# Sigmoid attention in nine pieces a quad, with the moves of the turned sums on GpSimd

## The edit

The two tiles of 256 columns become one (nine tiles of 512, two of them now holding parts of two key blocks each, with the accumulator's first write named by FIRST_TOUCH). The chunks of the next quad are spread: three go behind tiles 5, 6 and 8, the fourth behind tile 0 of its own quad, and TensorE's waits for copied chunks are placed by tile. The turned sums have two buffers. The moves and the residual of all quads but the last run on GpSimd; the last quad's stay on VectorE. The chunks of the first quad use the upper four banks, and its values are made behind its chunks instead of ahead of them.

```diff
@@ -479,20 +479,23 @@
 ROWS = PARTS * DH1
 
 
-CUTS = [[(0, 0, 512)], [(3, 384, 128), (1, 128, 384)], [(2, 256, 256)], [(0, 512, 512)], [(1, 512, 512)],
-        [(2, 512, 512)], [(3, 512, 512)], [(4, 512, 512)], [(7, 896, 128), (5, 640, 384)], [(6, 768, 256)]]
+CUTS = [[(0, 0, 512)], [(3, 384, 128), (1, 128, 384)], [(2, 256, 256), (0, 512, 256)], [(6, 768, 256), (0, 768, 256)],
+        [(1, 512, 512)], [(2, 512, 512)], [(3, 512, 512)], [(4, 512, 512)], [(7, 896, 128), (5, 640, 384)]]
 NT = len(CUTS)
-
-
-DIAGONALS = [0, 1, 2, 7, 8, 9]
+FIRST_TOUCH = [(0, 0, 512), (0, 512, 256)]
+
+
+DIAGONALS = {0: 1, 1: 2, 2: 1, 3: 1, 7: 1, 8: 2}
 LOW_HALF_DONE = 2
-HIGH_HALF_FIRST = 3
+HIGH_HALF_FIRST = 2
 RING1 = 6
 BEHIND = 2
 
 
-STACK_AT = {5: ("q", 0), 6: ("q", 1), 7: ("k", 0), 8: ("k", 1)}
-CHUNKS = [("q", 0), ("q", 1), ("k", 0), ("k", 1)]
+CHUNKS = [("q", 0), ("k", 0), ("q", 1), ("k", 1)]
+STACK_AHEAD_AT = {5: ("q", 0), 6: ("k", 0), 8: ("q", 1)}
+STACK_OWN_AT = {0: ("k", 1)}
+STACKED_BEFORE = {0: 2, 2: 3, 3: 4}
 MOVES = QUAD * QUAD
 
 
@@ -535,8 +538,8 @@
         k_act = in_work()
         rest = in_work()
 
-        squares = work[:, 0:T]
-        out_rows = work[:, T:T + NB * QUAD * DH1].rearrange("p (n j d) -> p n j d", n=NB, j=QUAD)
+        squares = [work[:, n * T:(n + 1) * T] for n in range(2)]
+        out_rows = work[:, 2 * T:2 * T + NB * QUAD * DH1].rearrange("p (n j d) -> p n j d", n=NB, j=QUAD)
         a = [z_t[:, n * 2 * T:(n + 1) * 2 * T].rearrange("p (j q) -> p j q", j=QUAD) for n in range(RING1)]
 
         w3 = sb("w3", [P, 3, P])
@@ -633,7 +636,28 @@
         def chunk_bank(s, chunk):
 
             n = CHUNKS.index(chunk)
-            return psum[:, n * HALF:(n + 1) * HALF] if s == 0 else acc[:, 0:HALF]
+            return psum[:, (4 + n) * HALF:(5 + n) * HALF] if s == 0 else acc[:, 0:HALF]
+
+        def move(eng, engine, s, n):
+
+            j, c = n // QUAD, n % QUAD
+            if n == 0:
+                eng.wait_ge(acc_read[0], s + 1)
+                eng.wait_ge(acc_read[1], s + 1)
+                if s > 0:
+                    eng.wait_ge(y3_ready, s)
+            elif engine is nc.gpsimd:
+                eng.wait_ge(rows_ready, s * MOVES + n)
+            engine.tensor_copy(out_rows[32 * c:32 * c + 32, :, j, :],
+                               squares[s % 2][32 * j:32 * j + 32, :].rearrange("p (n c d) -> p n c d", n=NB, c=QUAD)[:, :, c, 0:DH1]
+                               ).then_inc(rows_ready, 1)
+
+        def residual3(eng, engine, s):
+            eng.wait_ge(rows_ready, s * MOVES + MOVES)
+            b, h0 = s // (QUADS // B), s % (QUADS // B) * (QUAD * DH1)
+            x2_part, y3_part = (x[:, bass.ds(b * NB, NB), bass.ds(h0, QUAD * DH1)].rearrange("p n (j d) -> p n j d", j=QUAD)
+                                for x in (x2, y3))
+            engine.tensor_tensor(y3_part, out_rows, x2_part, ALU.add).then_inc(y3_ready, 1)
 
         @block.sync
         def _(sp):
@@ -658,6 +682,11 @@
                 nc.gpsimd.memset(values[n][:, :, :, :], 0.0).then_inc(values_zeroed, 1)
             pool.wait_ge(small_loaded, 16 * 5)
             last_part["gpsimd"](pool)
+            pool.wait_ge(last_part["setup_done"], 1)
+            for s in range(QUADS - 1):
+                for n in range(MOVES):
+                    move(pool, nc.gpsimd, s, n)
+                residual3(pool, nc.gpsimd, s)
 
         @block.tensor
         def _(pe):
@@ -746,6 +775,10 @@
 
             def scores(s, t):
 
+                if t in STACKED_BEFORE:
+                    pe.wait_ge(stack_ready, s * len(CHUNKS) + STACKED_BEFORE[t])
+                if tile_number(s, t) == 1:
+                    pe.wait_ge(stack_ready, len(CHUNKS))
                 for pair in range(2):
                     if unit_number(s, t, pair) >= SLOTS:
                         pe.wait_ge(attn_ready, unit_number(s, t, pair) - SLOTS + 1)
@@ -765,7 +798,7 @@
                 if t == 0:
                     pe.wait_ge(values_ready, s + 1)
                     pe.wait_ge(acc_read[0], s)
-                    pe.wait_ge(stack_ready, min(s + 1, QUADS) * len(CHUNKS))
+                    pe.wait_ge(stack_ready, (s + 1) * len(CHUNKS))
                 if t == HIGH_HALF_FIRST:
                     pe.wait_ge(acc_read[1], s)
                 n = tile_number(s, t)
@@ -776,7 +809,7 @@
                 for i, q0, width in CUTS[t]:
                     for j in range(QUAD):
                         m = pe.matmul(acc[32 * j:32 * j + 32, q0:q0 + width], values[s % 2][:, i, j, :],
-                                      a[n % RING1][:, j, col:col + width], start=(i == 0), stop=True, skip_group_check=True)
+                                      a[n % RING1][:, j, col:col + width], start=((i, q0, width) in FIRST_TOUCH), stop=True, skip_group_check=True)
                     col += width
                 m.then_inc(steps_done, 1)
 
@@ -785,14 +818,15 @@
             for chunk in CHUNKS:
                 stack(0, chunk)
             for s in range(QUADS):
-                pe.wait_ge(stack_ready, (s + 1) * len(CHUNKS))
                 for t in range(NT):
                     scores(s, t)
                     n = tile_number(s, t) - BEHIND
                     if n >= 0:
                         weigh(n // NT, n % NT)
-                    if t in STACK_AT and s < QUADS - 1:
-                        stack(s + 1, STACK_AT[t])
+                    if t in STACK_AHEAD_AT and s < QUADS - 1:
+                        stack(s + 1, STACK_AHEAD_AT[t])
+                    if t in STACK_OWN_AT and s > 0:
+                        stack(s, STACK_OWN_AT[t])
             for t in range(NT - BEHIND, NT):
                 weigh(QUADS - 1, t)
             last_part["tensor"](pe)
@@ -972,7 +1006,7 @@
 
             def mask(s, t):
 
-                n, count = tile_number(s, t), len(CUTS[t])
+                n, count = tile_number(s, t), DIAGONALS[t]
                 dve.wait_ge(attn_ready, 2 * n + 2)
                 diagonals = a[n % RING1][:, :, 0:count * P].rearrange("p j (c w) -> p j c w", c=count)
                 nc.vector.tensor_tensor(diagonals, diagonals,
@@ -991,29 +1025,10 @@
 
 
                 dve.wait_ge(steps_done, tile_number(s, NT - 1 if half else LOW_HALF_DONE) + 1)
-                if half == 0 and s > 0:
-                    dve.wait_ge(rows_ready, s * MOVES)
+                if half == 0 and s > 1:
+                    dve.wait_ge(rows_ready, (s - 1) * MOVES)
                 cut = slice(half * HALF, (half + 1) * HALF)
-                nc.vector.transpose(squares[:, cut], acc[:, cut]).then_inc(acc_read[half], 1)
-
-            def move(s, n):
-
-                j, c = n // QUAD, n % QUAD
-                if n == 0:
-                    dve.wait_ge(acc_read[0], s + 1)
-                    dve.wait_ge(acc_read[1], s + 1)
-                    if s > 0:
-                        dve.wait_ge(y3_ready, s)
-                nc.vector.tensor_copy(out_rows[32 * c:32 * c + 32, :, j, :],
-                                      squares[32 * j:32 * j + 32, :].rearrange("p (n c d) -> p n c d", n=NB, c=QUAD)[:, :, c, 0:DH1]
-                                      ).then_inc(rows_ready, 1)
-
-            def residual3(s):
-                dve.wait_ge(rows_ready, s * MOVES + MOVES)
-                b, h0 = s // (QUADS // B), s % (QUADS // B) * (QUAD * DH1)
-                x2_part, y3_part = (x[:, bass.ds(b * NB, NB), bass.ds(h0, QUAD * DH1)].rearrange("p n (j d) -> p n j d", j=QUAD)
-                                    for x in (x2, y3))
-                nc.vector.tensor_tensor(y3_part, out_rows, x2_part, ALU.add).then_inc(y3_ready, 1)
+                nc.vector.transpose(squares[s % 2][:, cut], acc[:, cut]).then_inc(acc_read[half], 1)
 
             def statistics3(g):
                 dve.wait_ge(y3_ready, (g // (GROUPS // B) + 1) * (QUADS // B))
@@ -1022,48 +1037,48 @@
             def apply3(g):
                 norm_apply(nc, dve, norm3, g, y3[:, rows(g), :], y3[:, rows(g), :], x3_ready)
 
-            def finish(s):
-
-                for n in range(MOVES):
-                    move(s, n)
-                residual3(s)
+            def next_stacked(s, chunk):
+                if s < QUADS - 1:
+                    stacked(s + 1, chunk)
+
+            def split_experts():
+                dve.wait_ge(experts_loaded, 16 * EXPERT_LOADS)
+                nc.vector.tensor_copy(experts["w1_hi"][:, :], experts["w1"][:, :]).then_inc(w1_high, 1)
+                dve.wait_ge(w1_high, 1)
+                nc.vector.tensor_tensor(experts["w1_lo"][:, :], experts["w1"][:, :],
+                                        experts["w1_hi"][:, :].bitcast(F32), ALU.subtract)
 
             dve.wait_ge(values_zeroed, 2)
-            prepare(0, 0)
             for chunk in CHUNKS:
                 stacked(0, chunk)
+            prepare(0, 0)
             for s in range(QUADS):
-                last = s == QUADS - 1
+                if s > 0:
+                    stacked(s, ("k", 1))
```

(32 more changed lines are left out.)

## The computation

```python
x_h = x.reshape(B, T, H, HD)                      # H = 16 heads of HD = 8
Q, K, V = x_h * sign(bv_q), x_h * sign(bv_k), x_h * sign(bv_v)
scores = einsum('bqhd,bkhd->bhqk', Q, K) * HD ** -0.5
attn = where(causal, sigmoid(scores * 4.0), 0.0)
out = einsum('bhqk,bkhd->bqhd', attn, V).reshape(B, T, D)
x = layernorm(x + out)
```

## Where the time went without the edit

| what | us |
|---|---|
| median of 3 runs | 673.25 (673.23 to 673.76) |
| profiled execution, its own time | 678.39 |
| span of the profiled execution | 676.5 |
| TensorE matmuls busy | 597.7 |
| ScalarE busy | 473.8 |
| VectorE busy | 453.3 |
| GpSimd busy | 55.7 |

### Profiler output for the unedited kernel

One profiled execution on the slowest core, in us unless ns is written; L12 is line 12 of the kernel. 1 busy time (PEld: TensorE's weight loads), 2 busy tenths in 40 slices (PEclk: granted clock), 3 DMA queues, 4 the chain that ended last, 5 costly groups with the idle time before them and its releaser, 6 DMA issues. The chain is left out here.

```text
span 676.5 us, 11945 instructions
## 1 busy us (share of the span) xinstructions
PE 597.7 (88%) x4331; PEld 351.9 (52%) x4331; DVE 453.3 (67%) x1364; ACT 473.8 (70%) x849; POOL 55.7 (8%) x143
## 2 busy tenths in 40 slices
PE   5799999999999999999888875788888888759995
PEld 4565556665566655555448864222222232238884
DVE  3666777667766667777642687465655655887887
ACT  4687877877877878778750455697877888834542
POOL 0111111111111111111121000000000000000000
PEclk9899999999999999999999797698988999959998
DMA  5000000000000000000004020000000000000000
GB/s 190 1 2 1 1 0 1 1 1 1 1 1 1 1 1 1 2 1 1 2 0 153 1 65 0 1 1 1 1 1 1 1 1 1 1 1 1 0 33 32
DMA packets 4442, 8.66 MB, mean 13 GB/s; under 512 B 896, under 2 KB 2976, under 8 KB 4128
## 3 DMA queue, kind: packets, MB, share of 16 engines
q1 hardware_dynamic: 4384, 7.90, 3.4%
HBM read 6.85 MB, written 1.05 MB: 12 GB/s over the span
## 5 line engine op out<-in xcount | busy, mean ns | idle before, releaser
L297 ACT ACTIVATE a_e<-a_e,a_min 128x1024 f32<-128x1024 f32 (+7 forms) x256 | 195.3, 765 | 37.8 <-DVE a_min L355 37.0
L355 DVE CUSTOM_DVE_ANT_0 a_e<-psum,a_masks 128x1024 f32<-128x1024 f32 (+7 forms) x256 | 179.9, 754 | 40.8 <-PE psum L208 40.7
L857 ACT ACTIVATE z_t<-psum 128x1024 f32<-128x1024 f32 (+1 forms) x160 | 137.8, 951 | 27.3 <-PE psum L756 26.9
L223 PE MATMUL psum<-a_e,a_vs 128*64 128x512 f32 (+3 forms) x768 | 142.5, 498 | 5.0 <-POOL a_vs L420 4.2
L223 PEld LDWEIGHTS psum<-a_e,a_vs 128*64 128x64 f32 x768 | 47.4, 136 | 80.6 <-issue 43.2
L778 PE MATMUL psum<-z_t,m_v 128*32 128x512 f32 (+3 forms) x768 | 82.3, 517 | 4.5 <-DVE z_t L978 4.5
L208 PE MATMUL psum<-a_qh,a_kh 64*128 64x384 f32 (+3 forms) x384 | 74.3, 382 | 4.2 <-DVE a_min L355 4.2
L420 POOL TENSOR_TENSOR a_vs<-a_v,a_rec 128x128 f32<-128x128 f32 x128 | 52.1, 407 | 299.9 <-DVE a_rec L363 209.6
L208 PE MATMUL psum<-a_qh,a_kl 64*128 64x384 f32 (+3 forms) x384 | 67.1, 343 | 0.0
L208 PE MATMUL psum<-a_ql,a_kh 64*128 64x384 f32 (+3 forms) x384 | 66.7, 342 | 0.0
L208 PEld LDWEIGHTS psum<-a_qh,a_kh 64*128 64x128 f32 x384 | 36.7, 186 | 41.2 <-DVE a_min L355 23.4
(11 more groups left out here) (157 smaller groups left out, 804.4 us busy)
## 6 DMA issues: line engine op xcount, KB each, us to landing
z_t<-in_x_t SPq DMA_DIRECT2D x2, 512.0 KB, 5.2
m_work<-in_x_rows SPq DMA_DIRECT2D x1, 1024.0 KB, 4.7
m_choice<-in_choices SPq DMA_DIRECT2D x1, 1024.0 KB, 6.4
z_t<-in_w SPq DMA_DIRECT2D x2, 512.0 KB
out<-z_t SPq DMA_DIRECT2D x4, 256.0 KB, 2.1
z_t<-in_w_kq SPq DMA_DIRECT2D x1, 896.0 KB, 8.5
z_t<-in_w_v SPq DMA_DIRECT2D x1, 512.0 KB, 5.3
wo<-in_w_o SPq DMA_DIRECT2D x1, 512.0 KB, 9.2
```

What stands on the lines that cost most here:

```text
L223: m = pe.matmul(z_acc[h * DH0:(h + 1) * DH0, c0:c1], v_scaled[i][:, h, :], e[h][i][:, c0:c1], start=(PLACE[i] == 0), stop=True, skip_group ...
L297: nc.scalar.activation(e[h][i][:, :], e[h][i][:, :], ACT.Exp, bias=row_min[:, h, i:i + 1], scale=-1.0, accum_out=row_sum[:, h, i:i + 1]).t ...
L355: nc.vector.tensor_tensor_reduce(e[h][i][:, :], scored(s, what, i, h), masks[:, T - w:T], 1.0, LARGEST, ALU.add, ALU.min, row_min[:, h, i: ...
L857: nc.scalar.activation(a[n % RING1][:, 2 * pair:2 * pair + 2, 0:width_of(t)], slot_of(s, t, pair), ACT.Sigmoid, scale=4.0 * DH1 ** -0.5).t ...
```

## Timing with the edit

New time over old: 0.9727, so faster.

| kernel | median us | ratio to before (95% interval) |
|---|---|---|
| before (same chip) | 673.24 (673.15 to 673.76) | |
| changed | 654.83 (653.42 to 659.18) | 0.9727 (0.9673 to 0.9781) |

The change takes 18.4 us off. The profiled execution of the changed kernel took 659.18 us, with a span of 656.5 us, against 678.39 us and 676.5 us.

What follows compares the result with a forecast made beforehand. ScalarE was taken to pace the sigmoid attention; a quad of 16.8 us sigmoids plus 0.5 us gaps takes 17.3 us, 2.3 us less. Eight quads' 18.4 us and about 1 us at the start give about 19 us: 654 us, between 648 and 664.

Steps and rivals of the forecast that it cites:

- picture of the bound: Sigmoid attention: ScalarE sets the pace, its sigmoids busy 137.8 us of a 161.2 us stage; TensorE 135.2, VectorE 96.4.
- the turn of the low half stood behind the moves: VectorE, each quad: sixteen moves (3.43 us) and residual (0.42 us) precede the turn; first chunk's matmul waits 1.29 us, ScalarE idles 1.38 us.
- the sum: Whole kernel: 18.4 us over eight quads, about 1 us at the first quad's start, nothing behind the stage: about 19 us.
- the moves have to leave VectorE: VectorE, each quad: without moves and residual its work falls from 12.5 to 8.6 us, so the turn comes early.
- the spread chunks close ScalarE's small gaps: ScalarE, each quad: chunks leaving four consecutive tiles removes gaps of 0.16 to 0.35 us at three chunks.
- the merge as sigmoid work only: ScalarE, each quad: 18 sigmoids of 1024 columns replace 16 and four of 512, taking 16.8 us.
- The slower clock: Quads at lower granted clock (one at 0.92 lasts 21.07 us) should lose somewhat more than 2.3 us; no size given.
- The start: First quad: its scores start after two chunks instead of four, for about 1 us.
- The way to a slower kernel: GpSimd's moves: at 1.3 us each plus 1 us residual, quads take 21.8 us, kernel about 686 us; slower had chance 0.05.

## Review

### Why the prediction was right, and where its reasons were not

The prediction said 654 us and the kernel took 654.83 us. Its picture of the bound was right: ScalarE paces the stage, and after the change it is busy for 16.92 us of every 17.40 us quad, where 17.3 us was forecast, with 0.48 us of gaps where 0.5 us was estimated. It was also right that the turn of the low half stood behind the moves. The reasons given for getting rid of the gaps were only partly right, and that the sum came within 1 us is partly luck, as the terms below show.

**The main cause of the gain is the place of the turn in VectorE's order; the full tiles are the second, of about the same size in the medians (7.2 and 7.9 us).** Before, VectorE put the turned sums of the quad before in order, by sixteen moves and a residual, ahead of turning the low half of the accumulator, and TensorE's first chunk waited 1.28 us for that turn in each of the six steady quads. In the kernel before, taking the moves out of the turn's way (onto GpSimd, with a second buffer, and nothing else) made the undisturbed quad 1.34 us shorter, 19.58 to 18.24 us, and the kernel 7.2 us faster, 670.65 to 663.44 us; no steady quad of that run had a lower clock. The merged tile, with the chunks' new places, took off the other 0.84 us a quad, 18.24 to 17.40 us. In the traces, then, the order accounts for 8.0 us of the six steady quads and, as far as the clock fell because of the wait, for 5.9 us more; tiles and chunks account for 5.0 us. In the medians the changed kernel with ten tiles (its moves on GpSimd) took 662.50 us, and with nine tiles and the moves on VectorE behind the turn 654.65 us, so that there the tiles are worth 7.9 us. They are worth that only with the turn out of the moves' way: putting the moves back on VectorE directly ahead of the turn, in the otherwise changed kernel, made it 683.77 us, slower than the kernel before. Against the 654.65 us with the same moves on the same engine behind the turn, those 29.1 us are the price of the order alone in nine tiles, where the turn comes later than it did before and TensorE waits 2.65 us for it.

**That the moves have to leave VectorE** was a step that failed. The prediction took VectorE's load, 12.5 us a quad falling to 8.6 us, as what lets the turn come early. The load fell to 9.57 us only, and it did not matter: with all moves on VectorE, in its idle times behind the turn, it worked 12.96 us a quad and the quad took 17.42 us, the same as with GpSimd. What the moves needed was a later place. By the program they also need the second buffer of turned sums there, without which the next turn would overwrite what they read; no run took it away.

**That the spread chunks close ScalarE's small gaps** failed too. Put back into consecutive tiles they cost 0.09 us a quad (17.50 against 17.41 us), and the kernel's time was the same (654.90 against 655.31 us). The gaps closed because the two half-width tiles became one full one: with the ten tiles put back, everything else as in the changed kernel, a quad took 18.50 us and the kernel 662.50 us. The prediction counted the merge as sigmoid work only, about 0.4 us a quad; the measured 1.10 us is 0.31 us of work and the rest gaps. In the trace, TensorE has a full tile to weigh during a half tile, and at times a chunk to build, while ScalarE has half the work. With the chunks in a row in both kernels the merge was worth 0.74 us a quad.

**The slower clock was mis-sized, and so was the sum.** The prediction had 18.4 us from eight quads at 2.3 us, about 1 us from the start, and let the slow-clock quads lose "somewhat more" without a number. In the traces the six steady quads lost 2.18 us each (13.1 us), the first and the last together 2.1 us, and 5.9 us came with the clock: 21.1 us in the stage. So the eight quads were counted about 3 us too high, mostly because the last, which has no chunks, gained only 0.1 us; and the clock, in these traces, stood for more than that difference. The start was as forecast: from the first chunk's matmul to the first sigmoid 5.38 us became 4.51 us, though in the traces that matmul itself came 1.5 us later.

**The way to a slower kernel**, a GpSimd at 1.3 us a move, did not come: sixteen moves took about 6.3 us of a 17.40 us quad, 231 ns at the median, and the residual 0.74 us, against 186 ns and 0.42 us on VectorE. The Trainium skill's page "GPSIMD Engine Reference" (4.1 Engine selection) has GpSimd at roughly line rate for one input and about two times slower than VectorE for two; the trace agrees, with factors of 1.2 and 1.7.

What stays open: how much of the difference of the medians is the clock. Its 5.9 us come from the one profiled execution of the kernel before, which took 5.1 us more than the median; in it the fall follows the wait in three of six quads, and no run held the clock and the wait apart. In ten tiles no run kept the moves on VectorE behind the turn, so order and load were told apart in nine tiles only.

### What to carry to other kernels

When one engine waits for a short instruction of another, look at what stands ahead of that instruction in its queue, before counting the queue's load: here 3.85 us of work a quad, for which TensorE does not wait, cost the kernel 29 us in front of a 0.7 us transpose and nothing measurable behind it. A second buffer is what the program needed for the later place, and idle time on the same engine was as good as another engine. Where one engine feeds another tile by tile, equal tiles can matter beyond the work they save: here a small tile left the consumer idle while the producer did its full-size share for the neighbours, and it cost 0.74 to 1.10 us a quad, of which about 0.3 us was work. And what one part of a change is worth depends on the others: the nine tiles gained about 8 us with the turn out of the way, and with the moves ahead of it the same nine tiles ran slower than the kernel before.

### What the runs showed of the hardware

Behind a wait of TensorE for 1.28 us the granted clock was 0.50 in three of the six steady quads before the change, and 1.00 in the other three; with the wait at 2.65 us it fell in all six, and in steady quads without such a wait (17.40 to 18.50 us long) it was 1.00. The loss is more than the wait: matmuls of 0.51 us took 0.80 us for the next microseconds, and such quads took 1.5 to 2.9 us longer than the undisturbed 19.58 us. The two levels, 1.2 and 2.4 GHz, are those that the Trainium skill's page "TensorE: Matmul & The Clock Gate" (What's actually happening) gives; the trace agrees, with granted clocks of 0.50 and 1.00.

GpSimd's moves slow down beside VectorE's masks. In the changed kernel the median move took 231 ns and the longest 1132 ns. Of its 112 moves, the 21 that lie under a mask for most of their time took 610 to 1132 ns, and all others 226 to 237 ns, those beside a transpose out of PSUM too (229 to 233 ns). In the 1.23 us in which VectorE applied one mask, an operation on two inputs in SBUF, GpSimd was busy for 1.17 us with parts of two moves, as these two stretches of its moves show, the first under the mask, the second with VectorE mostly idle:

```profile
466.99:468.22 1.23, 0.00 (x0) 1.17 (x2) 1.00 0.00 0
...
469.51:470.66 1.15, 0.00 (x0) 0.90 (x5) 1.00 0.00 0
```

The columns there are VectorE's and GpSimd's busy time on moves, the granted clock, the DMA share and GB/s. The Trainium skill's page "GPSIMD Engine Reference" (1. Specifications) names contention with VectorE's instructions that have two SBUF inputs, and the trace agrees. VectorE's masks hardly grew: those of 1024 columns took 1222 ns on average in both kernels, those of 512 columns 690 ns against 678 ns before.
